# Masks of the transposed scores written into the bank by ScalarE instead of a mask product on TensorE

## What was changed

In the jobs T whose mask covers the whole bank (all 12 of each "s" unit, and every third of each "c" unit: 128 of 192), TensorE no longer issues the mask product. ScalarE copies the mask (broadcast over the heads) into the bank right after the exponential that read it, having waited for that exponential to be complete; TensorE then waits for that copy and adds the score products with `start=False`. The other 64 jobs T keep their mask product. Two mask products on TensorE, behind the job KS of unit 1, open the two banks once.

```diff
+SEEDED = {"s": (0, 1, 2), "c": (2,)}
...
+def seeded(job):
+    k, j = divmod(job, JOBS)
+    return k < len(UNITS) and j % 3 in SEEDED[UNITS[k][0]]
+def seeds_by(job):
+    return sum(seeded(i) for i in range(job % 2, job + 1, 2))
...
 TensorE, KS:
+                if k == 1:
+                    pe.wait_ge(masks_ready, 1)
+                    for bank in byk:
+                        bank_mask(bank, causal_k, 4, P, 0).then_inc(armed, 1)
...
 TensorE, T_:
                 job = JOBS * k + j
-                wait(pe, exp_ready, job - 1)
                 g, i = divmod(j, 3)
                 bank = byk[job % 2]
+                if seeded(job):
+                    pe.wait_ge(byk_seeded[job % 2], seeds_by(job))
+                else:
+                    wait(pe, exp_ready, job - 1)
                 if i < 2:
                     h0, w = 4 * g + 2 * i, KEYS0[layer]
-                    last = bank_scores(bank, mk0[layer], 2, w, 0, lambda h: ...
+                    if not seeded(job):
+                        bank_mask(bank, mk0[layer], 2, w, 0)
+                    last = bank_scores(bank, 2, w, lambda h: ...
...
 ScalarE, KS:
+                if k == 1:
+                    act.wait_ge(masks_ready, 1)
+                    act.wait_ge(armed, 2)
+                    seed(0)
+                    seed(1)
...
+            def seed(job):
+                k, j = divmod(job, JOBS)
+                layer, _ = UNITS[k]
+                if j % 3 < 2:
+                    mask, heads = mk0[layer], 2
+                else:
+                    mask, heads = mk1[layer], 4
+                w = mask.shape[2]
+                nc.scalar.activation(byk[job % 2][:, 0:heads * w].rearrange("p (h t) -> p h t", t=w),
+                                     mask[:, :, :].broadcast_to([P, heads, w]), ACT.Copy).then_inc(byk_seeded[job % 2], 1)
...
 ScalarE, T_:
                 nc.scalar.activation(dst, src, ACT.Exp, scale=0.25).then_inc(exp_ready, 1)
+                if seeded(job + 2):
+                    act.wait_ge(exp_ready, job + 1)
+                    seed(job + 2)
```

More of the change, by code:

```diff
@@ L325, in attention_and_experts @@
         byk_full = sems("byk_full", 2); exp_ready = sem("exp_ready")
+        armed = sem("armed"); byk_seeded = sems("byk_seeded", 2)
         pv_full = sem("pv_full"); yT_ready = sem("yT_ready")
@@ L538, in QC, with bank_mask, bank_scores @@
                 work_job("QC", k, lambda bank: by_feature(bank, wc["q"], 0, x1_T))
-            def bank_scores(bank, mask, heads, w, at, emit_pair):
+            def bank_mask(bank, mask, heads, w, at):
                 mw = mask.shape[2]
-                nc.tensor.matmul(bank[:, 0:heads * w].rearrange("p (h t) -> p h t", t=w)[:, :, at:at + mw], identb[:, :],
-                                 mask[:, :, :].broadcast_to([P, heads, mw]), start=True, stop=False, skip_group_check=True)
+                return nc.tensor.matmul(bank[:, 0:heads * w].rearrange("p (h t) -> p h t", t=w)[:, :, at:at + mw], identb[:, :],
+                                        mask[:, :, :].broadcast_to([P, heads, mw]), start=True, stop=False, skip_group_check=True)
+            def bank_scores(bank, heads, w, emit_pair):
                 for i in range(heads):
@@ L562, in N @@
                     h0 = 4 * g
-                    last = bank_scores(bank, mq0[layer], 4, P, 0, lambda h: (q[0:KR, h0 + h, 0:P], ks[0:KR, h0 + h, 0:P]))
+                    bank_mask(bank, mq0[layer], 4, P, 0)
+                    last = bank_scores(bank, 4, P, lambda h: (q[0:KR, h0 + h, 0:P], ks[0:KR, h0 + h, 0:P]))
                 else:
                     h0, w = 4 * g + 2 * (i - 1), KEYS0[layer]
-                    last = bank_scores(bank, mq1[layer], 2, w, w - mq1[layer].shape[2],
-                                       lambda h: (q[0:KR, h0 + h, P:T], ks[0:KR, h0 + h, T - w:T]))
+                    bank_mask(bank, mq1[layer], 2, w, w - mq1[layer].shape[2])
+                    last = bank_scores(bank, 2, w, lambda h: (q[0:KR, h0 + h, P:T], ks[0:KR, h0 + h, T - w:T]))
                 last.then_inc(nat_full[job % 2], 1)
@@ L586, in T_ @@
                 job = JOBS * k + j
-                wait(pe, exp_ready, job - 1)
                 g, i = divmod(j, 3)
                 bank = byk[job % 2]
+                if seeded(job):
+                    pe.wait_ge(byk_seeded[job % 2], seeds_by(job))
+                else:
+                    wait(pe, exp_ready, job - 1)
                 if i < 2:
                     h0, w = 4 * g + 2 * i, KEYS0[layer]
-                    last = bank_scores(bank, mk0[layer], 2, w, 0, lambda h: (ks[0:KR + MR, h0 + h, 0:P], q[0:KR + MR, h0 + h, 0:w]))
+                    if not seeded(job):
+                        bank_mask(bank, mk0[layer], 2, w, 0)
+                    last = bank_scores(bank, 2, w, lambda h: (ks[0:KR + MR, h0 + h, 0:P], q[0:KR + MR, h0 + h, 0:w]))
                 else:
                     h0 = 4 * g
-                    last = bank_scores(bank, mk1[layer], 4, P, 0, lambda h: (ks[0:KR + MR, h0 + h, P:T], q[0:KR + MR, h0 + h, P:T]))
+                    if not seeded(job):
+                        bank_mask(bank, mk1[layer], 4, P, 0)
+                    last = bank_scores(bank, 4, P, lambda h: (ks[0:KR + MR, h0 + h, P:T], q[0:KR + MR, h0 + h, P:T]))
                 last.then_inc(byk_full[job % 2], 1)
```

## The computation

```python
i = jnp.arange(t)[:, None]; j = jnp.arange(t)[None, :]
mask = (j <= i) & (j >= i - (W - 1))                       # W = 64
scores = jnp.where(mask, q @ k.T / 4, -jnp.inf)            # unit kind "s"
x = _layernorm(x + softmax(scores) @ v @ Wo.T + bo)
...
scores = jnp.where(causal, relu(q @ Wq + bq) @ relu(k @ Wk + bk).T / 4, NEG)   # unit kind "c"
out = softmax(scores) @ v + q
x = _layernorm(x + _layer_norm(out, gamma, beta))
...
x = _layernorm(x + top-2 mixture of experts(x))
```

## The kernel as it stood

| | |
|---|---|
| time, median of 3 runs | 586.54 us (586.06 to 588.23) |
| the profiled execution: its own time, its span | 587.89 us, 586.1 us |
| TensorE (PE) busy | 509.4 us, 87% |
| VectorE (DVE) busy | 339.0 us, 58% |
| ScalarE (ACT) busy | 211.9 us, 36% |
| L543 mask products `byk<-window_k`, 96 in all | 33.7 us busy, mean 351 ns |
| L543 mask products `byk<-causal_k`, 96 in all | 30.3 us busy, mean 316 ns |
| L786 exponentials `probs<-byk`, 192 | 105.7 us busy, mean 564 ns |

### Profiler output for the unedited kernel

One profiled execution on the slowest core, in us unless ns is written; L12 is line 12 of the kernel. 1 busy time (PEld: TensorE's weight loads), 2 busy tenths in 40 slices (PEclk: granted clock), 3 DMA queues, 4 the chain that ended last, 5 costly groups with the idle time before them and its releaser, 6 DMA issues. The chain is left out here.

```text
span 586.1 us, 12698 instructions
## 1 busy us (share of the span) xinstructions
PE 509.4 (87%) x5028; PEld 395.4 (67%) x5028; DVE 339.0 (58%) x937; ACT 211.9 (36%) x474; POOL 146.4 (25%) x160
## 2 busy tenths in 40 slices
PE   6489888898999999999989798998897999999970
PEld 5257666576666776766766565676786888888860
DVE  2877546665667778679478858766254212242214
ACT  2024253444345455355465435553411011122103
POOL 4000030030021021022114276012026754242440
PEclk9689899899899999999999999899997999999995
DMA  5754442522433423522443326437757633898215
GB/s 162 191 145 125 134 129 55 146 74 63 118 106 81 135 77 84 161 67 74 126 104 90 110 97 213 132 87 257 241 176 222 197 53 46 257 306 250 25 15 152
DMA packets 69382, 77.38 MB, mean 132 GB/s; under 512 B 24094, under 2 KB 62621, under 8 KB 66252
## 3 DMA queue, kind: packets, MB, share of 16 engines
q1 hardware_dynamic: 52456, 37.77, 24.8%
q10 hardware_dynamic: 10724, 33.51, 16.5%
q0 software_dynamic: 6144, 5.29, 5.5%
HBM read 38.74 MB, written 13.74 MB: 90 GB/s over the span
## 5 line engine op out<-in xcount | busy, mean ns | idle before, releaser
L967 DVE TENSOR_REDUCE negm<-nat 128x4 f32<-128x512 f32 (+2 forms) x192 | 119.9, 641 | 65.0 <-PE nat L547 62.5
L786 ACT ACTIVATE probs<-byk 128x512 f32<-128x512 f32 (+1 forms) x192 | 105.7, 564 | 102.7 <-PE byk L547 88.4
L547 PE MATMUL nat<-arena 96*128 96x128 bf16 (+2 forms) x512 | 73.5, 247 | 0.0
L547 PE MATMUL byk<-arena 99*128 99x128 bf16 (+2 forms) x512 | 71.3, 241 | 0.0
L547 PEld LDWEIGHTS nat<-arena 96*128 96x128 bf16 x512 | 46.7, 101 | 16.3 <-issue 2.4
L547 PEld LDWEIGHTS byk<-arena 99*128 99x128 bf16 x512 | 45.6, 99 | 17.4 <-issue 0.7
L1241 POOL TENSOR_TENSOR resk<-fk,parts_k 128x512 f32<-128x512 f32 x8 | 9.3, 1156 | 157.8 <-ACT fk L727 106.6
L543 PE MATMUL nat<-window_q,identb 128*128 128x384 bf16 (+1 forms) x96 | 35.1, 366 | 11.3 <-DMA arena<-parts_k 6.7
L674 PE MATMUL work<-woT,arena 128*128 128x160 f32 x256 | 40.3, 312 | 3.1 <-issue 2.5
L674 PEld LDWEIGHTS work<-woT,arena 128*128 128x128 f32 x256 | 36.7, 196 | 5.1 <-issue 4.4
L674 PE MATMUL work<-yn_T,arena 128*128 128x160 f32 x256 | 38.9, 304 | 0.8
(11 more groups left out here) (189 smaller groups left out, 874.5 us busy)
## 6 DMA issues: line engine op xcount, KB each, us to landing
arena<-parts_q SPq DMA_DIRECT2D x96, 128.0 KB, 2.5
arena<-parts_k SPq DMA_DIRECT2D x96, 128.0 KB, 2.4
arena<-in_ffn_wi ACTq DMA_DIRECT2D x12, 1024.0 KB, 5.5
arena<-in_ffn_wo ACTq DMA_DIRECT2D x12, 1024.0 KB, 8.3
expert_x<-ranked ACTq DMA_DIRECT2D x4, 650.0 KB, 4.9
xres<-in_x ACTq DMA_DIRECT2D x8, 256.0 KB, 4.1
token_y<-xres SPq DMA_DIRECT2D x8, 256.0 KB, 2.5
xres<-token_y SPq DMA_DIRECT2D x8, 256.0 KB, 3.5
```

Of the source, the lines that this page charges most:

```text
L547: last = nc.tensor.matmul(bank[:, i * w:(i + 1) * w], lhsT, rhs, start=False, stop=(i == heads - 1), skip_group_check=True)
L786: nc.scalar.activation(dst, src, ACT.Exp, scale=0.25).then_inc(exp_ready, 1)
L967: V.tensor_reduce(dst, src, AX, ALU.max, negate=True).then_inc(nat_free[job % 2], 1)
```

## Timing with the edit

The edit cost 4.2% of the run time.

The changed kernel took 612.41 us (median of four runs, 607.31 to 617.21), the kernel before 586.3 us beside it. The ratio is 1.0415, with a 95% interval of 1.0363 to 1.0468: 4% slower, where a small gain was forecast. The ratios in this document leave out a run that is over 1.5% above the fastest of its kernel, as that of 617.21 us is here.

The account below looks back on a forecast made before the run. The prediction took TensorE as busiest (33.9 of 40 us where the change acts), though two banks tie it to VectorE and ScalarE. Its sum was 586.5 - 21 + 14 = 579.5, about 580 us, range 568 to 597 us.

Parts of the forecast that it names:

- the removed products: TensorE, 128 mask products in jobs T: about 25 us of work from start to start, 21 us of it on the path.
- the longer link from exponential to copy to job T: Between an exponential and its bank's next job T: 10 us from longer waits plus 4 us from new gaps.
- ScalarE's other outputs: ScalarE's outputs other than the exponentials and mask copies: somewhat later, priced at nothing.
- still has room: ScalarE, on average, has room for 128 copies of 0.5 to 0.6 us each, about 75 us more.
- the forecast of 25 us: ScalarE's busy time, where the change acts, goes from 16 to some 25 of 40 us.
- 21 waits already there: TensorE's waits for exponentials before 21 mask products, 10.1 us in all; each should grow by about 0.5 us.
- 4 us for new ones: Gaps before jobs T that had less than 0.6 us of slack open new waits, put at 4 us.
- the 34 waits for VectorE: TensorE waits for VectorE 34 times before a mask product, 19.8 us in all; some removed work only lengthens these.
- The way to the other side: ScalarE paces groups of jobs T in windowed units: 32 us added against 21 saved, about 598 us; slower, chance 0.35.

## Review

### Why the prediction was wrong

The prediction took 21 us off for the removed products and added 14 us for the longer link from exponential to copy to job T, which gave about 580 us. The kernel took 612.4 us.

**The main cause** is the time of the copies on ScalarE, which runs its instructions in the program's fixed order. The 128 copies take 70 us there (96 of 530 ns, 32 of 601 ns), and ScalarE's busy time rose from 211.9 to 278.5 us. Put into the kernel before, with all mask products kept, and written to a tile that nobody reads, the copies (each with its wait for the end of the exponential) took it from 585.9 to 607.4 us. Cut from 0.5 or 0.6 us to 0.18 us, with every wait of the change in place, they left it at 588.4 us.

**The mechanism that was priced at nothing.** The prediction said that "ScalarE's other outputs are somewhat later too, which I price at nothing". This is the step that failed most. It was reasoned from an average: ScalarE with 25 of 40 us "still has room". It had room, and the forecast of 25 us was good (23.8 measured from 80 to 120 us). But the room lies where ScalarE waits for TensorE, and the copies come in groups of jobs T, when TensorE is about to need the next exponential, the copy of `yT`, the transposed x1 or the rows of maxima. In the kernel whose copies nobody reads, the waits of TensorE's products grew from 4.3 to 7.9 us for exponentials, from 1.6 to 6.0 us for `yT`, from 0.8 to 4.5 us for the copies of transposed x1 (`x_T`) and from 3.7 to 5.2 us for the rows of maxima. In that kernel ScalarE is busy for 46% of the span, and for 61% (242.5 of 400 us) between 40 and 440 us, where the copies are.

**The link from exponential to copy to job T.** It was named as the place of the cost, at 14 us: 0.5 us more for each of 21 waits already there, and 4 us for new ones. The place was right: the products of the transposed scores had waited 4.3 us for exponentials, and now wait 18.7 us for copies, 14 us more. That the size came out is luck, because the 21 waits were misread. The view that gave them lists a wait of TensorE twice, once for the weight load and once for the product behind it. The kernel before, 40 to 400 us, with the two kept apart:

```profile
PEld nat L543 <- DVE negm L967: 12.0, 17, 1.7
...
PE nat L543 <- DVE negm L967: 7.8, 17, 1.5
...
PEld byk L543 <- ACT probs L786: 6.8, 16, 1.4
...
PE byk L543 <- ACT probs L786: 3.3, 5, 1.1
```

So the 34 waits for VectorE (19.8 us) were 17, in which the products stood for 7.8 us, and of the 21 waits for exponentials (10.1 us) 5 held up a product, for 3.3 us. The growth came mostly from new waits, 7 before and 22 after over the whole span, and not from 21 old ones. In the time, with the mask products kept in both, making TensorE wait for each copy took the kernel from 607.4 to 614.1 us, about 7 us. The link was taken for the whole cost, and was the smaller part.

**The saving.** The size of the removed work was about right: 25 us by distances from start to start, and TensorE's busy time fell by 19.4 us when the products were simply left out. But 21 us of the 25 were put on the path. Without product and without copy the kernel took 577.9 us, 8 us less than before. The rest went into longer waits, of which the profile (of a run of 583.67 us) shows those for VectorE first: for the row maxima of `nat` from 8.8 to 14.1 us, for `mp` (the bfloat16 parts of the maxima) from 2.6 to 4.7 us, and for exponentials from 4.3 to 6.0 us. The prediction had seen waits for VectorE and took off only 4 us for them. So TensorE, busy for 85% of the stretch from 80 to 120 us, did not set its pace alone.

**Where the 8 us went in the change.** In the changed kernel with its mask products written over the copies all the same (614.1 us), taking the products away gives back about 2 us (612.4 us), which is within the noise. TensorE's busy time went down by 16.1 us between the two profiles (518.0 to 501.9) and its idle time up by 11.9 (97.8 to 109.7). The clock goes with it. In the first 460 us the granted clock falls 7 times before and 13 times after the change, each time behind a gap or a thin stretch in TensorE's work. The clearest case after the change, on ScalarE and its DMA queue and then on TensorE:

```profile
80.54 0.60 ACT L832 ACTIVATE probs<-byk 128x512 f32<-128x512 f32 x1 [1.31 <-issue]
81.17 0.49 ACT L817 ACTIVATE byk<-window_k 128x384 f32<-128x384 bf16 x1
81.17 0.33 ACTq L877 DMA_DIRECT2D cT<-in_ctx_T  x1
81.54 0.45 ACTq L879 DMA_DIRECT2D wv_c<-in_w_c_v  x1
82.04 0.60 ACT L797 ACTIVATE x_T<-work 128x512 f32<-128x512 f32 x1 [0.38 <-issue]
```

```profile
79.63 0.39 PE L568 MATMUL nat<-arena 96*128 96x128 bf16 x4
82.73 2.39 PE L506 MATMUL work<-x_T,wq_c 128*128 128x256 f32 x8 [2.71 <-issue]
```

The projection of x1 waits for ScalarE's copy `x_T`, which comes behind an exponential, now also a mask copy, and two DMA issues. The mask copy waits for the end of the exponential, and the two issues start with it: from the start of the exponential to that of `x_T` it is 1.50 us, where it had been 1.03 us (82.83 to 83.86). Before the change, TensorE's idle time at this place was 1.87 us:

```profile
84.56 1.75 PE L493 MATMUL work<-x_T,wq_c 128*128 128x256 f32 x7 [1.87 <-issue]
```

Now it is 2.71 us, and then the clock falls, which it did not there before (1.00 from 84 to 88 us). The view of short stretches of the changed kernel, with the granted clock as the number behind POOL:

```profile
82.00:82.50 0.50, 0.00 (x0) 0.00 (x0) 0.00 (x0) 0.46 (x1) 0.00 (x0) 1.00 0.93 309
...
84.50:85.00 0.50, 0.50 (x2) 0.00 (x0) 0.00 (x0) 0.00 (x0) 0.50 (x1) 0.50 0.13 49
...
88.00:88.50 0.50, 0.50 (x7) 0.50 (x6) 0.50 (x2) 0.50 (x2) 0.00 (x0) 1.00 0.15 33
```

0.50 is 1.2 GHz and 1.00 is 2.4 GHz. TensorE had stood still for most of 80.0 to 82.7 us, and from about 84.1 to 87.5 us its products ran at the lower level. The Trainium skill, "TensorE: Matmul & The Clock Gate", section "Part 1: The HAM clock gate", gives these two levels and names the lower one that of an idle engine; the trace agrees, with the fall behind the idle gap. Over the whole span the mean clock was 0.958 before and 0.940 after in the profiled runs, which as a share of the span that the clock withheld is 0.042 x 586.1 = 24.6 us and 0.060 x 611.6 = 36.7 us. How much of those 12 us lies on the path was not isolated. The clock isn't the cause of the slowdown as a whole: with the copies put into a tile that nobody reads, the clock was 0.958 in the profiled run, as in the profile of the kernel before, and the span was still 605.6 against 586.1 us. Over all its runs that kernel had a slightly lower clock than the kernel before beside it (0.953 to 0.958 against 0.961 to 0.970), so a part of its 21 us may be clock; that was not isolated either.

**The way to the other side** that the prediction named, 598 us, was the link growing in every group of jobs T. It had the direction, but with the saving at its full 21 us and without ScalarE's other outputs, so that it too ended 14 us below the 612.4 us measured.

The sum, as the runs have it, each step by the difference of two medians: copies on ScalarE with nobody waiting +21; TensorE waits for them +7; mask products removed -2; together +26 us. Taken the other way round: mask products removed -8, copies of 8 columns with all their waits +10, their full length +24, again +26 us.

### What to carry to other kernels

Before work goes to an engine that is idle half of the time, look at when it is idle and at who takes its next outputs: added work delays everything behind it in the program's order. Here some 70 us of copies cost 21 us without anybody waiting for them, though they left ScalarE idle for 39% of the stretch they are in. When waits are counted, weight loads and products of TensorE are taken apart, as one wait can stand in both. The worth of removed work is found by leaving it out in one run, before a replacement is built: 25 us of products were worth 8. If the bank's first writer is to be another engine, both the handoff and the length of its instruction count: here 10 us and 24 us.

### What the runs showed that was not expected

Moving the copies to just ahead of the next exponential made the kernel with unread copies 6 us faster and the change 5 us slower, although TensorE's waits for `yT` fell in both (6.0 to 4.0 us, and 4.9 to 2.3 us). In the change the waits changed their name and not their sum: TensorE's idle time was 109.7 us before the move and 110.3 us after it.

A copy of a 128x512 mask took 601 ns into the bank and 630 ns into the spare tile. The Trainium skill, "ScalarE: Activation LUTs", section "Step-by-step: what each stage is for", says that ScalarE writes faster into PSUM than into SBUF, and these two durations agree with it. The gain is 5% of a copy; what mattered here was that a copy of 8 columns took 180 ns, so that the other 421 ns of the long one are its columns.
